# Cross-attention LSTM with a mixture of experts: small products in column tiles of 64, gate biases copied by ScalarE, attention's sums in the scores' bank

## The edit

The product of h for attention's output, the transpose of the exponentials and that of the scaled values are done in two column tiles of 64 in place of four of 32. The four bf16 bias products of each turn are gone: ScalarE copies a float32 bias tile from SBUF to the gates' bank after the gates' tanh has read it, and the x products, which wait for that copy, add to it; only the first step's bias is put there by a float32 product with the identity. Attention's sums move from the gates' bank to that of the scores, and group 0's output product with h comes behind `tail_values` (which waits for VectorE to have read that bank) in place of ahead of it. The biases are loaded in eight broadcast transfers and prepared with fewer VectorE instructions.

```diff
@@ -116,11 +107,10 @@
         wh = sb("wh", [128, 128], F32)
         wq = sb("wq", [128, H], F32)
         wo = sb("wo", [128, 128], F32)
-        bi = sb("bi", [128, 4, 128], F32)
-        bh = sb("bh", [128, 4, 128], F32)
-        bhi = sb("bhi", [128, 4, 128], BF16)
-        b3 = sb("b3", [128, J, 4, 32], BF16)
-        ones = sb("ones", [128, NB], BF16)
+
+        bi = sb("bi", [128, 4, 32], F32)
+        bh = sb("bh", [128, 4, 32], F32)
+        bias = sb("bias", [128, 4, 32], F32)
         onesf = sb("onesf", [B, 128], F32)
         bo = sb("bo", [128, 1], F32)
         ew = sb("ew", [128, E, 128], F32)
@@ -183,7 +173,7 @@
 
 
         ps_gates = [bank[g][:, 0:128] for g in range(G)]
-        ps_atT = [bank[g][:, 128:128 + NB] for g in range(G)]
+        ps_atT = [bank[2 + g][:, 384:384 + NB] for g in range(G)]
         ps_row = [bank[2 + g][:, 0:PC] for g in range(G)]
         ps_a = [bank[2 + g][:, 256:256 + 2 * NB] for g in range(G)]
         ps_val = [bank[4 + g][:, 0:128] for g in range(G)]
...
@@ -379,8 +370,10 @@
         @block.scalar
         def _(act):
             act.dma_start(xa[:, :], x_tb[0:128, :]).then_inc(s_xa, 16)
-            act.dma_start(bi[:, :, :], b_ih).then_inc(s_bw, 16)
-            act.dma_start(bh[:, :, :], b_hh).then_inc(s_bw, 16)
+            for q in range(J):
+                part = slice(32 * q, 32 * q + 32)
+                act.dma_start(bi[part, :, :], b_ih[0:1, :, part].to_broadcast([32, 4, 32])).then_inc(s_bw, 16)
+                act.dma_start(bh[part, :, :], b_hh[0:1, :, part].to_broadcast([32, 4, 32])).then_inc(s_bw, 16)
             act.dma_start(bo[:, :], b_out).then_inc(s_bw, 16)
             act.dma_start(wf[:, :, :], w_gates).then_inc(s_w, 16)
 
@@ -416,6 +409,10 @@
                 act.activation(tg[g][:, 0:4, :].rearrange("p m h -> p (m h)"), ps_gates[g], ACT.Tanh)\
                     .then_inc(s_tg, 1)
 
+            def place_bias(k, g):
+                act.wait_ge(s_tg, k + 1)
+                act.copy(ps_gates[g], bias[:, :, :].rearrange("p m h -> p (m h)")).then_inc(s_bp, 1)
+
             def c_tanh(k, g):
                 act.wait_ge(s_c, k + 1)
                 act.activation(tc[g][:, :], c2[g], ACT.Tanh, scale=0.5).then_inc(s_tc, 1)
@@ -431,13 +428,18 @@
                 act.activation(attn_all[:, t, g * NB:(g + 1) * NB], ps_atT[g], ACT.Tanh, bias=bo[:, 0:1])\
                     .then_inc(s_at, 1)
 
-            act.wait_ge(s_bw, 48)
+            act.wait_ge(s_bw, 144)
+            act.wait_ge(s_ws, 5)
             for t in range(T):
                 gates_tanh(2 * t, 0)
+                if t + 1 < T:
+                    place_bias(2 * t, 0)
                 if t >= 1:
                     attn(2 * t - 1, t - 1, 1)
                 c_tanh(2 * t, 0)
                 gates_tanh(2 * t + 1, 1)
+                if t + 1 < T:
+                    place_bias(2 * t + 1, 1)
                 c_tanh(2 * t + 1, 1)
                 if t % 2 == 0 and t // 2 + 1 < STEPS2:
                     copy_xT(t // 2 + 1)
...
@@ -503,23 +503,11 @@
             dve.tensor_scalar(wh[:, :], wf[:, 12, :], 0.5, None, ALU.mult).then_inc(s_ws, 1)
 
 
-            dve.wait_ge(s_bw, 48)
+            dve.wait_ge(s_bw, 144)
             dve.tensor_tensor(bi[:, :, :], bi[:, :, :], bh[:, :, :], ALU.add).then_inc(s_b, 1)
             dve.wait_ge(s_b, 1)
-            for m in (0, 1, 3):
-                dve.tensor_scalar(bi[:, m, :], bi[:, m, :], 0.5, None, ALU.mult).then_inc(s_b, 1)
-            dve.wait_ge(s_b, 4)
-            dve.tensor_copy(bhi[:, :, :], bi[:, :, :]).then_inc(s_b, 1)
-            dve.wait_ge(s_b, 5)
-            dve.scalar_tensor_tensor(out=bh[:, :, :], in0=bhi[:, :, :], scalar=mask(0), in1=bi[:, :, :],
-                                     op0=ALU.mult, op1=ALU.add).then_inc(s_b, 1)
-            dve.wait_ge(s_b, 6)
-            dve.tensor_copy(bhi[:, :, :], bh[:, :, :]).then_inc(s_b, 1)
-            dve.wait_ge(s_b, 7)
             for m in range(4):
-                dve.scalar_tensor_tensor(
-                    out=b3[:, :, SLOT[m], :], in0=bhi[:, m, :].rearrange("p (q h) -> p q h", q=J), scalar=mask(1),
-                    in1=bh[:, m, :].rearrange("p (q h) -> p q h", q=J), op0=ALU.mult, op1=ALU.add)\
+                dve.tensor_scalar(bias[:, SLOT[m], :], bi[:, m, :], 1.0 if m == 2 else 0.5, None, ALU.mult)\
                     .then_inc(s_ws, 1)
 
             ln1_stats(1)
@@ -730,19 +718,23 @@
                                       start=True, stop=True)
                 last.then_inc(s_vp, 1)
 
+            def half_of(n):
+                return slice(64 * n, 64 * n + 64)
+
             def quadrant(n):
                 return slice(32 * n, 32 * n + 32)
 
             def rows_of(j, rows):
                 return slice(32 * j, 32 * j + rows)
 
+            def open_gates(g):
+
+                mm(ps_gates[g], ident, bias[:, :, :].rearrange("p m h -> p (m h)"), start=True, stop=False,
+                   skip_group_check=True)
+
             def x_gates(t, g):
-
                 pe.wait_ge(s_xc, t // U + 1)
                 of_x = xT[t // U % 2][:, (t % U) * B + g * NB:(t % U) * B + (g + 1) * NB]
-                for q in range(J):
-                    mm(ps_gates[g][quadrant(q), :], ones[:, :], b3[:, q, :, :], start=True, stop=False,
-                       skip_group_check=True)
                 for q in range(J):
                     last = mm(ps_gates[g][quadrant(q), :], of_x, wg[:, 0, q, :, :], start=False, stop=False,
                               skip_group_check=True)
@@ -756,15 +748,14 @@
                               skip_group_check=True)
                 last.then_inc(s_gates, 1)
 
-            def h_uses(g, is_last):
-
-                of_h = hT[g][:, PAD:]
-                if not is_last:
-                    for q in range(J):
-                        mm(ps_gates[g][quadrant(q), :], of_h, wg[:, 2, q, :, :], start=False, stop=False,
-                           skip_group_check=True)
+            def h_gates(g):
                 for q in range(J):
-                    mm(ps_atT[g][quadrant(q), :], wh[:, quadrant(q)], of_h, start=is_last, stop=False,
+                    mm(ps_gates[g][quadrant(q), :], hT[g][:, PAD:], wg[:, 2, q, :, :], start=False, stop=False,
+                       skip_group_check=True)
+
+            def h_out(g):
+                for n in range(2):
+                    mm(ps_atT[g][half_of(n), :], wh[:, half_of(n)], hT[g][:, PAD:], start=True, stop=False,
                        skip_group_check=True)
 
             def scores(g, pairs):
@@ -778,8 +769,8 @@
 
             def transpose_exp(k, g):
                 pe.wait_ge(s_ex, k + 1)
-                for q in range(J):
-                    mm(ps_a[g][quadrant(q), 0:NB], expo[g][:, quadrant(q)], sel, start=True, stop=True,
+                for n in range(2):
+                    mm(ps_a[g][half_of(n), 0:NB], expo[g][:, half_of(n)], sel, start=True, stop=True,
                        skip_group_check=True)
                 for i in range(NP):
                     last = mm(ps_a[g][rows_of(i, TC), NB:], expo[g][:, 2 * SA:], sel2, start=True, stop=True,
@@ -803,8 +794,8 @@
 
             def transpose_attn(k, g):
                 pe.wait_ge(s_vs[g], k // G + 1)
-                for q in range(J):
-                    last = mm(ps_atT[g][quadrant(q), :], vs[g][:, quadrant(q)], sel, start=False, stop=True,
+                for n in range(2):
+                    last = mm(ps_atT[g][half_of(n), :], vs[g][:, half_of(n)], sel, start=False, stop=True,
                               skip_group_check=True)
                 last.then_inc(s_aT, 1)
 
@@ -832,9 +823,10 @@
                 pe.transpose(ps_zT, z[:, :], ident).then_inc(s_zT, 1)
 
             pe.wait_ge(s_ws, 5)
-            pe.wait_ge(s_ms, G + 1)
+            pe.wait_ge(s_ms, G)
             pe.wait_ge(s_kc, 10)
             for g in range(G):
+                open_gates(g)
                 x_gates(0, g).then_inc(s_gates, 1)
             pe.wait_ge(s_vc, 10)
 
@@ -842,7 +834,8 @@
                 ka, kb = 2 * t, 2 * t + 1
                 if t >= 1:
                     attn_gates(ka, t, 0)
-                    h_uses(1, False)
+                    h_gates(1)
+                    h_out(1)
                     transpose_attn(kb - 2, 1)
                 if t % 2 == 0 and t // 2 + 1 < STEPS2:
                     transpose_x(t // 2 + 1)
@@ -853,19 +846,21 @@
                 if t >= 1:
                     attn_gates(kb, t, 1)
                 if t + 1 < T:
-                    pe.wait_ge(s_tg, ka + 1)
+                    pe.wait_ge(s_bp, ka + 1)
                     x_gates(t + 1, 0)
                 pe.wait_ge(s_hT, ka + 1)
                 scores(0, (3, 2, 1, 0)).then_inc(s_sc, 1)
                 if t + 1 < T:
-                    pe.wait_ge(s_tg, kb + 1)
+                    pe.wait_ge(s_bp, kb + 1)
                     x_gates(t + 1, 1)
                 pe.wait_ge(s_hT, kb + 1)
                 scores(1, (3, 2, 1))
```

(23 more changed lines are left out.)

## The program it belongs to

```python
def step(carry, x_t):                       # xs = layernorm(x), 128 steps in order
    h, c, attn = carry
    gates = concat([x_t, attn]) @ W_ih.T + b_ih + h @ W_hh.T + b_hh
    i, f, g, o = split(gates, 4)
    c = sigmoid(f) * c + sigmoid(i) * tanh(g)
    h = sigmoid(o) * tanh(c)
    q = h @ Wq.T
    alpha = softmax(einsum('bc,bsc->bs', q, context))
    ctx = einsum('bs,bsc->bc', alpha, context)
    attn = tanh(concat([ctx, h]) @ Wout.T + b_out)
    return (h, c, attn), attn
x = x + scan(step)(layernorm(x))
# then: x = x + sum over the gated experts of gelu(layernorm(x) @ expert_w.T + expert_b)
```

## Where the time went without the edit

| | us |
|---|---|
| median of 3 runs | 1211.06 (1203.42 to 1212.35) |
| profiled execution, its own time | 1214.49 |
| its span | 1212.7 |
| TensorE matmul busy | 1117.7 (92%), 34490 matmuls |
| TensorE weight load busy | 825.7 (68%) |
| VectorE busy | 723.3 (60%) |
| ScalarE busy | 496.6 (41%) |
| GpSimd busy | 238.1 (20%) |

### Profiler output for the unedited kernel

One profiled execution on the slowest core, in us unless ns is written; L12 is line 12 of the kernel. 1 busy time (PEld: TensorE's weight loads), 2 busy tenths in 40 slices (PEclk: granted clock), 3 DMA queues, 4 the chain that ended last, 5 costly groups with the idle time before them and its releaser, 6 DMA issues.

```text
span 1212.7 us, 76186 instructions
## 1 busy us (share of the span) xinstructions
PE 1117.7 (92%) x34490; PEld 825.7 (68%) x34490; DVE 723.3 (60%) x3351; ACT 496.6 (41%) x1549; POOL 238.1 (20%) x584
## 2 busy tenths in 40 slices
PE   4999999999999999999999999989999999979998
PEld 2677777777777777777677777767777767744443
DVE  4456555556556555555555555555555555549998
ACT  1333333333333333333333333333333333329887
POOL 1011111111111111111111111011111111018997
PEclk9999999999999999999999999999999999989999
DMA  5000000000000000000000000000000000001222
GB/s 224 5 14 13 13 9 13 12 14 14 13 13 13 11 11 13 13 14 13 13 13 9 13 14 13 13 13 14 9 13 14 13 13 13 9 22 43 72 73 76
DMA packets 25459, 28.15 MB, mean 23 GB/s; under 512 B 3248, under 2 KB 20016, under 8 KB 24624
## 3 DMA queue, kind: packets, MB, share of 16 engines
q1 hardware_dynamic: 24416, 21.84, 5.6%
q10 hardware_dynamic: 720, 1.44, 0.3%
HBM read 19.08 MB, written 4.19 MB: 19 GB/s over the span
## 4 chain that ended last, share of the span: by engine, by line
PE 87%; issue 5%; DVE 4%; ACT 2%; DMA 2%; POOL 0%; SPq 0%; POOLq 0%
PE bank L774 24%; PE bank L799 17%; PE bank L906 9%; PE bank L792 7%; PE bank L755 7%; PE bank L764 5%; PE bank L747 4%; PE bank L807 3%; DVE aw L555 2%; PE bank L785 2%; PE bank L782 2%; PE bank L767 2%; ACT ctx_attn L431 1%; PE bank L823 1%; PE bank L744 1%
## 5 line engine op out<-in xcount | busy, mean ns | idle before, releaser
L774 PE MATMUL bank<-keys,hT 128*8 128x154 f32 (+3 forms) x8192 | 339.2, 295 | 4.6 <-issue 2.3
L799 PE MATMUL bank<-vals,aw 128*6 128x128 f32 (+3 forms) x8192 | 317.9, 273 | 12.8 <-issue 11.5
L774 PEld LDWEIGHTS bank<-keys,hT 128*8 128x8 f32 (+3 forms) x8192 | 192.0, 89 | 78.1 <-DVE hT L562 36.4
L799 PEld LDWEIGHTS bank<-vals,aw 128*2 128x2 f32 (+3 forms) x8192 | 211.7, 89 | 28.1 <-issue 25.7
L412 ACT ACTIVATE expo<-masked,neg_max 128x154 f32<-128x154 f32 x256 | 109.1, 426 | 231.3 <-DVE neg_max L542 231.3
L416 ACT ACTIVATE tg<-bank 128x128 f32<-128x128 f32 x256 | 71.2, 278 | 136.2 <-PE bank L755 135.4
L792 PE MATMUL bank<-tails,aw 128*8 128x128 f32 x2048 | 111.0, 274 | 17.2 <-issue 1.7
L755 PE MATMUL bank<-wg,ctx_attn 128*32 128x128 f32 x2032 | 112.1, 279 | 13.5 <-issue 1.4
L555 DVE TENSOR_TENSOR aw<-bank,cst 128x64 f32<-128x64 f32 x256 | 57.6, 225 | 105.6 <-PE bank L785 96.2
L764 PE MATMUL bank<-wg,hT 128*32 128x128 f32 x2032 | 114.1, 273 | 4.3 <-issue 3.8
L431 ACT ACTIVATE ctx_attn<-bank,bo 128x32 f32<-128x32 f32 x256 | 73.8, 288 | 105.6 <-PE bank L807 105.0
(11 more groups left out here) (102 smaller groups left out, 1782.5 us busy)
## 6 DMA issues: line engine op xcount, KB each, us to landing
ctx_attn<-in_ctx_dup SPq DMA_DIRECT2D x4, 1024.0 KB, 13.1
xb<-in_x_tbd SPq DMA_DIRECT2D x64, 64.0 KB, 1.9
xo<-in_x_tbd SPq DMA_DIRECT2D x16, 256.0 KB, 2.7
out<-res SPq DMA_DIRECT2D x16, 256.0 KB, 2.0
xa<-in_x_tbd SPq DMA_DIRECT2D x63, 64.0 KB, 2.7
wf<-in_w_gates ACTq DMA_DIRECT2D x1, 832.0 KB, 12.5
ew<-in_expert_w SPq DMA_DIRECT2D x1, 512.0 KB, 15.1
bi<-in_b_ih ACTq DMA_DIRECT2D x1, 256.0 KB, 4.2
```

The lines of the kernel that those rows point to most:

```text
L774: last = mm(ps_row[g][rows_of(j, width), :], pair_of(hT[g], j * NP + i, i), keys[:, g * J * NP + j * NP + i, :], start=(i == NP - 1), stop ...
L799: last = mm(ps_val[g][rows_of(j, width), :], pair_of(aw[g], j * NP + i, i), vals[:, g * J * NP + j * NP + i, :], start=False, stop=(i == 0 ...
```

## Expected

TensorE, 87% of the chain of waits, was taken to bound the 128 steps; 1211 - 49 (0.38 us a step) - 7 = 1155 us, put at 1162 for possible latency chains, 8 times in 10 between 1130 and 1195.

## On the chip

New time over old: 1.081, so slower.

The changed kernel takes 1307.41 us (4 runs, 1307.06 to 1307.74) beside 1210.56 us for the kernel before: ratio 1.081, 95% interval 1.077 to 1.086. It is 8% slower, outside the range forecast and on the other side.

What follows compares the result with a forecast made beforehand.

Steps and rivals of the forecast that it cites:

- The step that failed: TensorE's small products: pairs of load and matmul cost about 28 ns each; exposed transposes save 0.11 us each, 0.38 us a step overall.
- its two products gain nothing: Group 1's output product and attention transpose: no gain, as the 0.28 us bias copy fills ScalarE's 0.25 us idle time.
- The way to the other side: 64-column matmuls might cost 64 ns each, saving nothing, with attention's tanh delayed: 1224 us; slower by over 1% had chance 0.04.
- The gaps in issue: TensorE's code arrives in transfers; issue gaps are 5% of the chain, 60 us, of which perhaps 7 us would go.
- The bias products: Bias loads on TensorE take 0.12 us before a 0.16 us wait for hT; removing them only lengthens that wait.
- The forecast's term for fewer instructions: TensorE's issue over the whole kernel: 12% fewer instructions take perhaps 7 us off the gaps.
- ScalarE's copy: Bias copy on ScalarE: some 0.28 us, filling the 0.25 us that ScalarE idled before attention's tanh.
- The rival that it delays this tanh by 0.1 us: Bias copy delays attention's tanh by 0.1 us a step; part of the 1224 us case, no chance of its own.
- Group 0's output product: Moves out of the shadow of placing the weights, so about 0.05 us of its 0.11 us gain is left.
- Loading and the prologue: Work ahead of the 128 steps: its time was to stay within 1 us.

## Afterwards

### Why the prediction was wrong

**The cause of the loss: switching the column tile size.** The changed kernel took 1307.4 us against 1210.6. With only the three small products put in column tiles of 64 in the kernel before, it took 1296.9 us against 1200.8, the same 8%. Each of five places in a step where TensorE goes from 32-column to 64-column tiles holds its weight loads for 0.20 to 0.27 us. Call a stretch of 64-column products between 32-column ones a visit. With the same instructions, five visits in a step took 1296.9 us, seven took 1385.4 and four 1274.2: the time rises with the number of visits, not with the number of products. The Trainium skill says it outright ("TensorEngine Tiling (Array Packing)", Tiling Modes, Key Properties): changing the tiling mode, not just the tile, drains the engine. The trace agrees for the way from 32 to 64 columns: the stop was 0.26 to 0.27 us behind products that move 154 columns and 0.20 to 0.22 behind those that move 128; behind products that move 32 the gap was 0.03 to 0.05.

**The step that failed.** The forecast priced the three products by load slots: eight of 28 ns become four, 0.11 us saved in each place that hides behind nothing. The slots were counted rightly (4092 matmuls fewer), but a product in 64-column tiles between 32-column neighbours takes its stop and 0.23 us more, 0.43 to 0.51 us, where it took 0.22 in quadrants. So such a place lost 0.2 to 0.3 us where 0.11 was to be gained. With the tiles alone, beside a step of the kernel before without a gap, each group's transpose of the exponentials cost about 0.30 us more, group 0's output product 0.28 and its transpose of attention 0.16. Group 1's visit cost next to nothing, since TensorE waits there for VectorE's scaled values with either tile; that its two products gain nothing was forecast. Together this is nearly all that the steps show: 7.68 us for that step before, 8.75 with the tiles alone.

**The way to the other side** was also looked for in the wrong place: the forecast asked whether a 64-column matmul is slow itself (64 ns each, from prologue products moving 128 columns), which gave 1224 us. The small ones aren't: where two 64-column products are neighbours, four loads pass in 0.11 us, 28 ns each as in quadrants. It treated each product by itself and never asked what stands beside it.

**The gaps in issue.** These are stretches in which TensorE starts nothing and waits for no result that the profile shows. The forecast had 60 us of them on the chain and hoped for 7. In the kernel before they made steps of 7.54 to 7.68 us last up to 9.30; the mean of 8.13 lies 0.45 to 0.59 us above a step without one, 58 to 76 us in 128 steps. With the stops they vanish (steps of 8.80 to 8.82 us). That is why the stops of the tiles alone, worth 128 x 1.07 = 137 us to 128 x 1.21 = 155, lengthened the mean step by only 0.62 us, 79 us in all. The measured 96 us stand beside runs in which the kernel before took 1200.8 us, 14 us less than in its kept trace. The spread of the times fits as well: 1203.4 to 1212.4 us before, 1307.1 to 1307.7 after. Whether the gaps are waits for code no run tested.

**The bias products** were said to stand before a wait for `hT`, so that taking them out gains nothing directly. That holds: with the tiles undone and the rest of the change kept, the shortest steps are no shorter (7.59 us, and 7.54 before). Yet that kernel took 1185.1 us against 1200.8, ratio 0.987 (0.981 to 0.992). The kept traces, which aren't from the same measurement and differ by twice as much, have fewer gaps with it: 3.4% of the chain against 5.2%. The forecast's term for fewer instructions gave 7 us for 32 pairs of load and matmul; here taking out 8 went with 16 us. That the fewer instructions are the reason is likely and not shown. In the full change nothing of it is left, because the stops have already used up the gaps: 1.081 with the whole change, 1.080 with the tiles alone.

**ScalarE's copy** took 0.27 us, as assumed, and fills the idle time ahead of attention's tanh. It costs nothing that can be seen: that tanh starts 0.36 us behind the loads of its transposes with the copy and without it (608.57 and 608.21 us in the changed kernel, 610.52 and 610.16 with the tiles alone). The rival that it delays this tanh by 0.1 us fails.

**Group 0's output product** was said to leave the shadow of placing the weights and to keep 0.05 of its 0.11 us. It did leave it: the loads of the tails' values now stand 0.13 us behind the last load ahead of them (603.89 us), a wait that the output product's loads used to fill. With its stop, this place lost 0.44 us in the full change, of which 0.10 comes back at group 1's exponentials. A full-change step is 8.81 us against 8.75 with the tiles alone. What the bank of attention's sums does by itself wasn't separated.

**Loading and the prologue** were to stay within 1 us and came to 3.9. TensorE's products for the context started again at 25.06 us after 7.2 us of idling, before at 24.57 after 2.3. The granted clock was then 0.50 of full speed from 24 to 28 us, which is 1.2 GHz, and 0.59 in the mean from 28 to 32, where the kernel before had 1.00: sixteen 64-column matmuls took 1.97 us in place of 1.09. The new product with the identity took 0.4 us more.

### What to carry to other kernels

Price a change of TensorE's tile shape by the borders that it makes with its neighbours, not by the instructions that it saves: here a visit to another column tile size cost 0.16 to 0.30 us net where no other wait hid it, more than the 0.11 that halving the product was to save. If a product must have another tile size, put it beside others of that size, behind products that move few columns, or where TensorE waits anyway. And where a kernel has gaps in issue, a slower engine may hide them, so compare the lengths of steps without a gap as well as the times, and compare times that were measured side by side.

### What the runs showed that I had not expected

- A 64-column visit of two loads and matmuls took as long as one of four: 0.23 us from its first load to the next 32-column load, against 0.24.
- The names in the list of waits mislead at such a stop: 34.0 and 27.6 us are put down to ScalarE's exponentials and scaled values, which in the step shown had come 0.20 and 0.24 us ahead of the loads.
- Gaps in TensorE's issue, 0.2 to 1.0 us long and about one in a step, all but disappear when the step grows from 8.13 to 8.57 us or more. Between 100 and 1000 us the weight loads had 57 us of them before and 21 us in the trace of the change without the tiles, which has 8 of 266 pairs of load and matmul fewer in a step.
